# Four graph layers in one kernel: other SBUF gaps, another order of the first input split, and early identity transposes

**Profile.** How to read it: one execution, slowest core, us unless ns; L and a number is a source line. 1 busy time by engine, 2 the same in 40 slices (tenths; PEclk the granted TensorE clock), 3 DMA queues, 4 the chain that set the end, 5 groups by cost and what they waited for, 6 DMA issues and landing times.

```text
span 1631.4 us, 44682 instructions
## 1 busy us (share of the span) xinstructions
PE 1568.1 (96%) x17402; PEld 1430.8 (88%) x17402; DVE 1313.9 (81%) x3133; ACT 1219.6 (75%) x4074; POOL 717.3 (44%) x710
## 2 busy tenths in 40 slices
PE   6899999999999999999999999999999999999986
PEld 5788999899999989999998999999899999998875
DVE  3577888888888888888888888888888888888754
ACT  4677877777887777788877778787777878777642
POOL 1344444445354444545444444544444454444311
PEclk9999999999999999999999999999999999999999
DMA  5101011110001111000111100111110011100000
GB/s 195 36 23 31 13 34 34 34 34 25 21 24 34 34 34 34 24 20 26 34 34 34 34 24 16 30 34 34 34 34 25 12 33 34 34 28 14 14 7 14
DMA packets 71426, 51.65 MB, mean 32 GB/s; under 512 B 4400, under 2 KB 69936, under 8 KB 70576
## 3 DMA queue, kind: packets, MB, share of 16 engines
q1 hardware_dynamic: 71216, 48.79, 10.0%
HBM read 40.39 MB, written 8.39 MB: 30 GB/s over the span
## 4 chain that ended last, share of the span: by engine, by line
PE 74%; ACT 20%; DVE 3%; issue 2%; POOL 1%; DMA 0%; SPq 0%; POOLq 0%; DVEq 0%; ACTq 0%
PE bank_A L401 14%; PE bank_B L401 8%; ACT E L704 6%; PE bank_B L631 6%; PE bank_C L401 6%; PE bank_A L445 5%; ACT E L766 5%; PE bank_B L445 4%; PE bank_A L631 3%; PE bank_A L419 3%; PE bank_B L413 3%; PE bank_A L431 2%; PE bank_X L552 2%; PE bank_A L527 2%; PE bank_X L563 2%; ACT xw_hi L799 2%
## 5 line engine op out<-in xcount | busy, mean ns | idle before, releaser
L847 POOL TENSOR_TENSOR E<-E,rsum 128x512 f32<-128x512 f32 x256 | 269.3, 1058 | 434.6 <-DVE rsum L941 298.2
L855 POOL TENSOR_TENSOR rstd<-var,minus_half 128x2 f32<-128x2 f32 x128 | 100.5, 785 | 203.3 <-DVE var L986 203.2
L835 POOL TENSOR_SCALAR absent<-absent 128x256 int32<-128x256 int32 x64 | 55.1, 861 | 243.1 <-DMA absent<-in_adj 243.1
L993 DVE TENSOR_SCALAR y<-y,mv,rstd 128x256 f32<-128x256 f32 x192 | 125.9, 696 | 28.9 <-POOL rstd L855 28.9
L752 ACT ACTIVATE kT<-bank_B,col 128x256 f32<-128x256 f32 x64 | 26.9, 471 | 110.9 <-PE bank_B L401 110.9
L934 DVE COPY_PREDICATED_SCALAR bank_A<-absent,fill 128x512 f32 x128 | 92.3, 743 | 16.4 <-PE bank_B L431 15.3
L401 PE MATMUL bank_A<-xT_hi,w_hi 128*128 128x256 f32 x384 | 101.7, 288 | 0.0
L401 PE MATMUL bank_A<-xT_hi,w_lo 128*128 128x256 f32 x384 | 99.1, 281 | 0.0
L704 ACT ACTIVATE E<-bank_A,nmax 128x128 f32<-128x128 f32 x256 | 91.2, 387 | 8.6 <-DVE nmax L937 8.6
L704 ACT ACTIVATE E<-bank_B,nmax 128x128 f32<-128x128 f32 x256 | 94.5, 440 | 0.0
L766 ACT ACTIVATE E<-bank_B,nmax 128x128 f32<-128x128 f32 x256 | 93.1, 415 | 0.0
(11 more groups left out here) (227 smaller groups left out, 6422.7 us busy)
## 6 DMA issues: line engine op xcount, KB each, us to landing
xt_in<-in_xt SPq DMA_DIRECT2D x64, 128.0 KB, 2.5
absent<-in_adj SPq DMA_DIRECT2D x64, 128.0 KB, 2.7
x_in<-in_x SPq DMA_DIRECT2D x32, 256.0 KB, 3.3
out<-y SPq DMA_DIRECT2D x32, 256.0 KB, 2.2
adj<-in_adj SPq DMA_DIRECT2D x32, 128.0 KB, 2.4
adjT<-in_adjt SPq DMA_DIRECT2D x32, 128.0 KB, 2.1
stage<-in_weights SPq DMA_DIRECT2D x3, 1024.0 KB, 9.5
row<-in_rows SPq DMA_DIRECT2D x1, 1024.0 KB, 8.0
```

What stands on the lines that cost most here:

```text
L847: nc.gpsimd.tensor_tensor(e, e, rs[:, part].unsqueeze(2).to_broadcast([P, SB, P]), ALU.mult).then_inc(e_sig.sem, 1)
L855: nc.gpsimd.tensor_tensor(rstd[part][:], var[part][:], minus_half[:], ALU.pow)\
L993: a = nc.vector.tensor_scalar(y[part][:, g, :], src[g], mv[part][:, g, 0:1], rstd[part][:, g:g + 1], ALU.subtract, ALU.mult)
```

**Timings so far.**

| what | value |
|---|---|
| median of 3 runs | 1634.06 us |
| the profiled execution, its own time | 1633.15 us |
| its span | 1631.4 us |
| TensorE (PE) busy | 1568.1 us, 96% |
| weight load (PEld) busy | 1430.8 us, 88% |
| VectorE (DVE) busy | 1313.9 us, 81% |
| ScalarE (ACT) busy | 1219.6 us, 75% |
| GpSimd (POOL) busy | 717.3 us, 44% |
| chain that ended last | PE 74%, ACT 20%, DVE 3%, issue 2% |
| PE busy in the 46 us from 800 us on | 45.81 us |
| PE busy in the 10 us from 30 us on | 7.77 us, granted clock 0.83 |

**Computes.**

```python
# layer 0: 8 heads of 32, four hops
q, k, v = x @ Wq.T + bq, x @ Wk.T + bk, x @ Wv.T + bv
p = softmax(where(adj == 0, -16384, q_h @ k_h.T))
z = v_h
for _ in range(4):
    z = 0.9 * (p @ z) + 0.1 * v_h
x = layernorm(x + z)
# layer 1: one head of 256, masked softmax
x = layernorm(x + softmax(mask(x @ Wq @ (x @ Wk).T / 16)) @ (x @ Wv) @ Wo + bo)
# layer 2: 8 heads of 32, masked softmax
x = layernorm(x + (softmax(mask(q_h @ k_h.T / sqrt(32))) @ v_h) @ Wo + bo)
# layer 3: mean over the neighbours of each of 4 labels, then a gated unit
agg = [((adj == d) / (count_d + 1e-8)) @ x for d in (1, 2, 3, 4)]
o = relu(concat(agg) @ Wd.T + bd)
r = sigmoid(o @ Wri.T + bri + x @ Wrh.T + brh)
z = sigmoid(o @ Wzi.T + bzi + x @ Wzh.T + bzh)
n = tanh(o @ Wni.T + bni + r * (x @ Wnh.T + bnh))
x = layernorm((1 - z) * n + z * x)
```

**Modification.** Three things. The unused tensors: the one of 64 bytes becomes 128 bytes, and two more, of 64 and 160 bytes, stand ahead of `xw` and ahead of `xT_hi`. The split of the first input moves ahead of the first weight split on ScalarE and VectorE; the first `k0` copy waits for the load of `col` and not for `cols_made`, on which `q2` now waits; and on VectorE `split.1` goes ahead of `cols`. TensorE runs 22 identity transposes as soon as the identity is made.

```diff
--- before.py
+++ after.py
@@ -79,7 +79,7 @@
         "sh.0@1 sh.3@5 e0.0 sc.1@2 sh.1@2 e0.1 pow.2@3 e0.2",
     ],
     "vector": [
-        "y2.0@4 hop2.1@4 lo3@5 cols@1 split.1@1 xv@2 y0.0@2 mask@4 y2.1@4 lo2@3 y0.1@2 bn.2@4 split.2@1 bn.0@2",
+        "y2.0@4 hop2.1@4 lo3@5 split.1@1 cols@1 xv@2 y0.0@2 mask@4 y2.1@4 lo2@3 y0.1@2 bn.2@4 split.2@1 bn.0@2",
         "agg.0@2 eps.0@2 xlo.0@5 nrm.0@2 agg.2@4 xlo.1@5 v2@3 eps.2@4 acc.0@5 acc.1@5 acc.2@5 fill2.0@3 fill0.0@1",
         "max2.0@3 lo1@2 max0.0@1 fill2.1@3 fill0.1@1 xlo.2@5 max2.1@3 max0.1@1 rec0.0@1 v0@1 split.3@2 rows@1 xlo.3@5",
         "acc.3@5 rec0.1@1 acc.4@5 acc.5@5 fill0.2@1 rec2.0@3 max0.2@1 fill0.3@1 max0.3@1 max1@2 o_hi@5 o_lo@5",
@@ -173,7 +173,8 @@
         fill0, fill2 = sb("fill0", [P, 1]), sb("fill2", [P, 1])
         minus_half = sb("minus_half", [P, G])
 
-        sb("gap", [P, 16])
+
+        sb("gap_0", [P, 32])
 
         x_in = sb("x_in", [P, G, D])
         xt_in = sb("xt_in", [P, NC, G, P])
@@ -206,6 +207,7 @@
 
         adjT3 = sb("adjT3", [P, G, P], I32)
         wT = [sb(f"wT_{u}", [P, G, LABELS, P], F32R) for u in range(2)]
+        sb("gap_1", [P, 16])
         xw = sb("xw", [P, 8 * D])
         agg = sb("agg", [P, G, D])
         xT3 = sb("xT3", [P, NC, GN])
@@ -218,6 +220,7 @@
 
         y = [sb(f"y{L}", [P, G, D]) for L in range(4)]
         xn = [sb(f"xn{L}", [P, G, D]) for L in range(2)]
+        sb("gap_2", [P, 40])
         xT_hi = [sb(f"xT_hi{L}", [P, NC, GN], F32R) for L in range(4)]
         xT_lo = [sb(f"xT_lo{L}", [P, NC, GN], F32R) for L in range(4)]
         stats = [sb(f"stats{L}", [P, G, 6]) for L in range(4)]
@@ -451,10 +454,12 @@
                 for _ in range(count):
                     nc.tensor.transpose(bank[:, 0:P], ident[:], ident[:])
 
+
+            pe.wait_ge(eye, 1)
+            keep_running(22, A3)
             for step, part, it in periods("tensor"):
                 if (step, part, it) in IDLE:
                     if it < ROUNDS // 2:
-                        pe.wait_ge(eye, 1)
                         keep_running(IDLE[step, part, it], A3)
                     else:
                         wait(pe, pt0_ready, ROUNDS - 1, 4)
@@ -675,18 +680,22 @@
                 nc.scalar.activation(group(w_hi, j), staged(j).rearrange("p s c d -> p (s c d)"),
                                      ACT.Copy).then_inc(w_read, 1)
 
+            def x0(it):
+                wait(act, xt_loaded, it, 32)
+                wait_before(act, proj0, it, 3)
+                nc.scalar.activation(flat(xT_hi[0]), xt_in[:].rearrange("p c g n -> p (c g n)"),
+                                     ACT.Copy).then_inc(x0_hi.sem, 1)
+
+            x0(0)
             split_hi(0)
             for step, part, it in periods("scalar"):
 
-                if step == "x0":
-                    wait(act, xt_loaded, it, 32)
-                    wait_before(act, proj0, it, 3)
-                    nc.scalar.activation(flat(xT_hi[0]), xt_in[:].rearrange("p c g n -> p (c g n)"),
-                                         ACT.Copy).then_inc(x0_hi.sem, 1)
+                if step == "x0" and not starts(it):
+                    x0(it)
                 if step in ("k0", "q0"):
                     i = "kq".index(step[0])
                     if starts(it) and step == "k0":
-                        act.wait_ge(cols_made, 1)
+                        act.wait_ge(col_loaded, 16)
                     wait(act, proj0, it, i + 1)
                     for c in range(NC):
                         a = nc.scalar.activation((kT0, qT0)[i][:, c, :], C0[:, c * GN:(c + 1) * GN], ACT.Identity,
@@ -753,6 +762,8 @@
                                                  bias=colc("bk2", c))
                     a.then_inc(k2_ready.sem, 1)
                 if step == "q2":
+                    if starts(it):
+                        act.wait_ge(cols_made, 1)
                     wait(act, proj2, it, 2)
                     for c in range(NC):
                         a = nc.scalar.activation(qT2[:, c, :], A2[:, c * GN:(c + 1) * GN], ACT.Identity,
@@ -891,13 +902,17 @@
             for t in mv:
                 nc.vector.memset(t[:, :, 2], LN_EPS)
             nc.vector.memset(ones[:], 1.0).then_inc(consts, 1)
+            def x0(it):
+                wait(dve, x0_hi, it, 1)
+                nc.vector.tensor_tensor(flat(xT_lo[0]), xt_in[:].rearrange("p c g n -> p (c g n)"),
+                                        flat(xT_hi[0]).bitcast(F32), ALU.subtract).then_inc(x0_lo.sem, 1)
+
+            x0(0)
             split_lo(0)
             for step, part, it in periods("vector"):
 
-                if step == "x0":
-                    wait(dve, x0_hi, it, 1)
-                    nc.vector.tensor_tensor(flat(xT_lo[0]), xt_in[:].rearrange("p c g n -> p (c g n)"),
-                                            flat(xT_hi[0]).bitcast(F32), ALU.subtract).then_inc(x0_lo.sem, 1)
+                if step == "x0" and not starts(it):
+                    x0(it)
                 if step == "l1w" and starts(it):
                     for n, scale, bank in L1_PROD:
                         dve.wait_ge(w_read, SPLIT[n])
```

**After the run.** New time over old: 0.9955, so close to no change.

The kernel after the change took 1625.23 us, the median of 15 runs (1620.8 to 1631.71), against 1634.15 us (1629.35 to 1637.46, 15 runs) of the kernel before: a ratio of 0.9955, 95% interval 0.9942 to 0.9968, that is 9 us less.

The account below looks back on a forecast made before the run. TensorE was taken to bound the kernel in mid-run (busy 96% of the span), loads, ScalarE and VectorE before 35 us; 1634.1 - 4.4 (start) + 0 (gaps) = 1629.7, a little less for the clock: 1629 us, range 1615 to 1635.

Parts of the forecast that it names:

- the start: First projection on: kT, held only by the third weight split, begins at 9.97 instead of 14.37 us, gaining 4.4 us.
- the gaps: Products with xT and oT: 64 bytes from the weights show no better pace than 32, so 0 us.
- scores and softmax follow it, so I pass on the whole 4.4 us: Behind kT at the start: second projection, scores and softmax move with it, so the total falls by 4.4 us.
- The transposes: TensorE's idle start: 22 cost 5.0 us less overlap and raise the clock earlier; given nothing, as the softmax chain sets steps.
- The rival on the slow side: Shifted products take oT's pace, 0.02/12 us more on about 5760: +9.6 us, 1639 us; chance of slower 0.09.
- the other way: Spacing cuts the product's 0.117 us by 2% over the same number, about 1616 us; chance of over 0.5% faster 0.30.

**Why the total came out near the prediction, and its parts did not.**

**The total.** 1629 us was forecast in a range of 1615 to 1635 us, and 1625.23 us was measured, against 1634.15 us before. The direction and the range held, but for other reasons than the ones given: the forecast gave the start all of the gain and the gaps none, and the runs show it nearly the other way round. That two errors almost cancelled is luck.

**Main cause: the gaps, forecast at 0.** The three unused tensors alone made the kernel 0.9941 times as long (0.9923 to 0.9958), 1621.06 against 1631.01 us, as much as the whole change with 0.9955. Moving only the inputs of the products (xT, high and low part) by 288 bytes gave 0.9949 by itself. The failed step was the one that read the trace as a ready experiment: the products' input xT lies 32 bytes from the weights in 128 and another input, oT, already 64, both take 1.40 to 1.42 us for twelve products, so 64 bytes show no better pace. The two paces were read rightly (118.2 and 118.0 ns apart, over 19 rounds) and so were the distances. The conclusion took for granted that nothing but the distance in 128 bytes counts. With everything moved on by 128 bytes, which leaves each distance in 128 as it was, oT's products went from 118.0 to 114.9 ns and the kernel was faster by 0.27% (0.9973). So oT's 64 bytes had not been a sample of what the change would do: it stood at 64 in 256 bytes, and the change puts it and xT at 192.

**From products to time.** In the trace after the change the products with xT are 118.2 - 116.0 = 2.2 ns closer, 132 in a round; those with oT 118.0 - 115.4 = 2.6 ns, 36 in a round; together 0.38 us. The round is 47.684 - 47.511 = 0.17 us shorter. Not all comes through, because TensorE then waits for others. From start to start, over the same 19 rounds, all products with xT, oT and zT (the input of layer 2's output projection) together take 0.36 us less in a round, the transposes of the softmax and what follows the last of them 0.15 us more, and the rest 0.04 us more. The largest single piece is one place in each round: behind the last softmax transpose, the next projection has to wait until ScalarE has read rT out of `bank_A`. From that transpose to the projection's first product it was 0.10 us and is 0.22 us. The waits of the weight load from 414 to 1320 us show it after the change (us in total, times, longest); before, they are too short to be listed:

```profile
PEld bank_A L404 <- ACT rT L826: 2.9, 14, 0.2
```

Behind the last round's mark 3.2 us more are gained (167.7 us before, 164.5 us after). There the trace of before has 3.4 us at the lower clock that the one after lacks. Two other traces with the old gaps show what such a stretch costs: with none the end took 166.5 us, with 6.8 us of it 169.2 us. So about 1.2 us belongs to the execution and 2.0 us to the kernel. The trace with only the gaps, whose start is as before (round 0 at 24.50 against 24.53 us), shows where its 9.1 us come from: 2.1 us up to round 9, 3.7 us from round 9 to 31 and 3.2 us behind.

**The start, forecast at -4.4 us.** Order and data flow went as forecast: kT, the copy behind the first projection, started at 9.06 us after the change, against a forecast of 9.97 us (14.37 us before), and the twenty-two transposes took 4.60 us for a forecast of 5.0. Round 0 was even 7.5 us ahead. The failed step was "scores and softmax follow it, so I pass on the whole 4.4 us". The second round was only 3.15 us ahead: ScalarE, which works in order, stood for 4.43 us on the load of the second round's input, and held back a copy for which TensorE waited 3.33 us. That load was issued 2.9 us earlier than before, at 11.8 us, but landed at 22.7 us; with the old start it landed at 22.5 to 24.6 us in five traces and nothing waited for it. And the stretch from 19.3 us on for 10.2 us ran at the lower clock (granted 0.51 from 19 to 29.5 us, where it was 1.00), after TensorE had waited 1.88 us at 16.5 us. Timed by itself the new start gave 0.9998 (0.9984 to 1.0011): nothing. Its one trace is 3.0 us ahead of the one of before up to the last round, but that is in part the luck of the pair: five traces with the old start and different gaps reach round 1 at 53.4 to 56.3 us, the one of before last, and three with the new start at 53.1 to 53.4 us, 1.4 us ahead on average. The end of the run then differs by up to 2.6 us between executions, as said above. Where the remaining 1.4 us go in the medians was not seen.

**The transposes, forecast at nothing.** That held. They did raise the clock: the first projection took 1.5 us, and 2.9 us before. The forecast had left it at the slow pace and at 9.2 us for its end, which came at 7.7 us, but that changed nothing, since the copy kT waited for the weight split. Without the transposes the kernel with the new start took 1631.94 against 1631.43 us. The Trainium skill, page "TensorE: Matmul & The Clock Gate", section "Part 1: The HAM clock gate (the "warmup" mystery)", says that the slow clock is the default and that activity releases it; the trace agrees, with the products 0.12 us apart behind the transposes and 0.21 us apart without. The granted clock in the profile's rows is 1.00 in both cases, so this rests on the distances alone; the same distance of 0.21 us is seen for the score products (kT with qT) in the stretch from 19.3 us on, whose granted clock is 0.50.

**The rival on the slow side**, that xT's products take the pace of oT and the kernel 1639 us, did not come about: the pace of oT itself fell. Its price had no ground either: the 0.02 us between the two runs of twelve came from one round, and over 19 rounds the products with oT were no slower than those with xT (118.0 against 118.2 ns). It also took 5760 products, where 132 with xT in each of 32 rounds are 4224. The rival that was named as the other way, a spacing that cuts the product by 2% for about 1616 us, had the right size for the products: 118.2 to 116.0 ns is 1.9%. Its time was 9 us too low because it took the start's 4.4 us along, which did not come, and because less than half of the saving reached the end of a round.

**What to carry to other kernels.**

A comparison found ready in a trace, two operands at different places with the same pace, rules out only the variable that differs between them: before a placement is written off, move one tensor with an unused one ahead of it, by more than one distance (128 and 288 bytes both told something here), and time it. In a kernel with TensorE busy all the time, a placement that takes 2% off the products is worth more than microseconds at the start, because it counts in every round. A gain at the start has to be followed to the next load that an in-order engine waits for; if the loads come no earlier, most of it ends there. And one pair of traces is no measure of a few microseconds at the start or the end: the same start, with different gaps, reached its second round up to 2.9 us apart.

**What was not expected of the hardware.**

The pace of back-to-back fp32r products of 256 columns depends on where in SBUF their operands lie, from 114.9 to 119.4 ns on average at full clock, and with it 0.8% of kernel time: 0.9941 with all three gaps, 1.0025 with all operands 0 apart. It depends on more than the place within 128 bytes: a shift of everything behind the weights by 128 bytes took oT's products from 118.0 to 114.9 ns. The pace comes in two levels, 113 to 115 and 117 to 118 ns, and at the better places a run of products takes now the one and now the other.

The Trainium skill, page "SBUF — State Buffer", section "SBUF: two separate sides", says that on the engine side only the port pair shared by VectorE and GpSimd causes contention, and that TensorE waits for no one. Here TensorE's products were slower or faster by the place of their operands, 119.4 against 115.0 ns with xT, so their pace is not one. Whether TensorE's two reads meet each other or those of other engines and transfers, no run here shows.

The Trainium skill, page "TensorE: Matmul & The Clock Gate", section "Wait — 56ns, not 53.3ns?", gives full-clock products a distance of the column count over 2.4 GHz and about 2.5 ns more, an estimate of 109 ns for 256 columns. No kernel here came to it on average; the best placement had 114.9 ns.

With both operands at the faster place the rounds did not settle on one length: after the change they took about 47.42, 47.51 or 47.62 us, in no fixed order, while those of before all took 47.67 to 47.69 us.
